# Layer 1's reciprocals by a ScalarE guess and one Newton step, and logarithm and exponential of the heads' sums at two places

**Profiler page.** How to read it: one execution, slowest core, us unless ns; L and a number is a source line. 1 busy time by engine, 2 the same in 40 slices (tenths; PEclk the granted TensorE clock), 3 DMA queues, 4 the chain that set the end, 5 groups by cost and what they waited for, 6 DMA issues and landing times.

```text
span 4059.8 us, 51297 instructions
## 1 busy us (share of the span) xinstructions
PE 3845.4 (95%) x19892; PEld 2112.4 (52%) x19892; DVE 2527.1 (62%) x3730; ACT 2098.9 (52%) x3377; POOL 429.5 (11%) x330
## 2 busy tenths in 40 slices
PE   3899999999999999999999999999999999999987
PEld 3446464464645546464464645546464464645534
DVE  2765766657666565766657666565766657666534
ACT  1254655546465454655546455454655546455463
POOL 2110202001020110201001020110202001020000
PEclk9799999999999999999999999999999999999998
DMA  2211201112020211101112021211101111021100
GB/s 66 61 32 45 50 22 42 32 45 50 22 53 22 63 32 45 50 22 42 32 45 50 22 51 24 63 32 45 50 22 42 32 45 50 22 51 25 52 1 11
DMA packets 55202, 158.54 MB, mean 39 GB/s; under 512 B 14800, under 2 KB 17584, under 8 KB 54960
## 3 DMA queue, kind: packets, MB, share of 16 engines
q1 hardware_dynamic: 54960, 155.26, 14.5%
HBM read 36.91 MB, written 16.78 MB: 13 GB/s over the span
## 4 chain that ended last, share of the span: by engine, by line
PE 81%; DVE 10%; ACT 4%; issue 2%; POOL 1%; DMA 0%; SPq 0%; ACTq 0%; DVEq 0%
PE lin L561 13%; PE lin L672 12%; PE lin L675 10%; PE lin L650 10%; PE maxp L614 10%; PE lin L694 9%; DVE mx L1156 6%; PE lin L614 4%; PE maxp L561 3%; PE lin L813 3%; PE lin L580 2%; ACT pr L902 2%; PE lin L658 2%; DVE sq L1135 1%; PE maxp L622 1%
## 5 line engine op out<-in xcount | busy, mean ns | idle before, releaser
L902 ACT ACTIVATE pr<-lin 128x512 f32<-128x512 f32 x2048 | 1075.3, 602 | 799.9 <-PE lin L650 797.5
L1156 DVE TENSOR_REDUCE mx<-maxp 128x1 f32<-128x512 f32 x1680 | 1103.3, 684 | 516.8 <-PE maxp L614 513.2
L650 PE MATMUL lin<-qs,ks 97*128 97x512 f32 x2048 | 779.9, 428 | 64.5 <-ACT pr L902 59.2
L614 PE MATMUL maxp<-ks,qs 96*128 96x512 f32 x1680 | 731.4, 456 | 36.9 <-DVE mx L1156 29.9
L1156 DVE TENSOR_REDUCE mx<-lin 128x1 f32<-128x512 f32 x624 | 425.0, 681 | 218.2 <-PE lin L614 215.9
L650 PEld LDWEIGHTS lin<-qs,ks 97*128 97x128 f32 x2048 | 383.8, 190 | 331.4 <-ACT pr L902 212.4
L672 PE MATMUL lin<-pr,vals 128*32 128x512 f32 x4096 | 549.1, 608 | 0.0
L675 PE MATMUL lin<-pr,ones 128*32 128x512 f32 x4096 | 539.5, 599 | 0.0
L614 PEld LDWEIGHTS maxp<-ks,qs 96*128 96x128 f32 x1680 | 322.9, 196 | 411.0 <-DVE mx L1156 313.1
L561 PE MATMUL lin<-act,w_s 128*128 128x512 f32 x1536 | 377.6, 400 | 3.4 <-DVE act L1228 3.4
L561 PEld LDWEIGHTS lin<-act,w_s 128*128 128x128 f32 x1536 | 287.9, 188 | 82.0 <-issue 13.1
(11 more groups left out here) (145 smaller groups left out, 3936.6 us busy)
## 6 DMA issues: line engine op xcount, KB each, us to landing
qs<-xc SPq DMA_DIRECT2D x192, 128.0 KB, 2.4
ks<-y SPq DMA_DIRECT2D x192, 128.0 KB, 2.4
qs<-act SPq DMA_DIRECT2D x192, 128.0 KB, 2.3
ks<-act SPq DMA_DIRECT2D x192, 128.0 KB, 2.4
xc<-in_x SPq DMA_DIRECT2D x16, 1024.0 KB, 5.0
xin<-in_x SPq DMA_DIRECT2D x16, 1024.0 KB, 7.1
out_y<-y SPq DMA_DIRECT2D x32, 512.0 KB, 2.8
xc<-in_w SPq DMA_DIRECT2D x2, 512.0 KB, 4.6
```

Source lines behind the costliest of these rows:

```text
L614: last = pe.matmul(bank, q[:, t * P:t * P + P], k[:, columns(n)], start=True, stop=True)
L650: pe.matmul(score_banks[unit % 3], ks[0:NEG + 1, h, kt * P:kt * P + P], qs[0:NEG + 1, h, columns(n)], start=True, stop=True).then_inc(scor ...
L902: nc.scalar.activation(probabilities(unit), score_banks[unit % 3], ACT.Exp, scale=SCALE).then_inc(exp_done, 1)
L1156: V.tensor_reduce(mx[:, n, item:item + 1], bank, AX.X, ALU.max).then_inc(ring_read, 1)
```

**Old kernel.**

- time, median of 3 runs: 4064.27 us (4063.75 to 4064.32)
- profiled execution: time: 4061.78 us
- profiled execution: span: 4059.8 us
- mean granted TensorE clock: 0.978
- TensorE matmul busy: 3845.4 us, 95%
- VectorE busy: 2527.1 us, 62%
- ScalarE busy: 2098.9 us, 52%
- GpSimd busy: 429.5 us, 11%
- share of the chain that ended last: PE 81%, DVE 10%, ACT 4%, issue 2%

**Task.**

```python
# layer 0, 8 heads of 32, on 16 images
attn = jax.nn.softmax(jnp.einsum('bhqd,bhkd->bhqk', q, k) * HEAD_DIM ** (-0.5), axis=-1)
out = jnp.einsum('bhqk,bhkd->bhqd', attn, v)
y = x_flat + out.transpose(0, 2, 1, 3).reshape(b, s, INNER) @ w_proj.T + b_proj
y = y + jax.nn.relu(layer_norm(y, g2, beta2) @ w1.T + b1) @ w2.T + b2
# layer 1, one head of 32 over 1024 positions
logits = jnp.einsum('bcq,bck->bqk', f, g)
x0 = jnp.einsum('bck,bqk->bcq', h, jax.nn.softmax(logits, axis=-1))
return (jnp.einsum('bcn,oc->bon', x0, wv) + bv[:, None]) * gamma[0] + x
```

**Patch.** Layer 1: VectorE's four reciprocals (64 partitions x 128 each) of the sums d are replaced. ScalarE computes a guess g = exp(-ln d) of all 512 columns after the fourth exponential of step 0. VectorE computes e = d*g and then (e - 2)*g, which is minus the reciprocal, in step 1, and each quotient is multiplied by -1 along with it. The two quotients of x0 stay in step 2.

Layer 0: the logarithm and the exponential of the sums, which stood back to back at one place, stand at two places with two of the step's exponentials between them. For heads 4 to 7 of the first query half the logarithm moves from step 24 to the start of step 25 (where nothing lies between the two), the exponential from step 24 into step 25, the three Newton and quotient operations of VectorE from step 25 to step 26, ScalarE's rounded copy from the middle to the end of step 26, and the low part from step 26 to step 27.

```diff
--- before.py
+++ after.py
@@ -118,15 +118,15 @@
 
 
 
-    PREVIOUS = {1: [("x0 reciprocal", i, 0) for i in range(3)],
-                2: [("x0 reciprocal", 3, 0)] + [("x0", n, 0) for n in range(NCH)], 4: [("x0 lo", 0, 0)]}
+    PREVIOUS = {1: [("x0 reciprocal", i, 0) for i in range(2)],
+                2: [("x0", n, 0) for n in range(NCH)], 4: [("x0 lo", 0, 0)]}
     OUT = [("out", m, n) for m in range(CT) for n in range(NCH)]
     NEXT_NORM = {10: [("lo", 0, 0)], 14: [("lo", 0, 1)]}
     QUOTIENTS = {11: [("quotient", 0, 0, 0)], 12: [("quotient", 0, 0, 1)],
                  13: [("quotient", 0, 0, 2)], 15: [("heads", 0, 0)],
                  18: [("quotient", 0, 1, 0), ("quotient", 0, 1, 1)],
                  19: [("quotient", 0, 1, 2)], 20: [("heads", 0, 1)],
-                 25: [("quotient", 1, 0, i) for i in range(3)], 26: [("heads", 1, 0)],
+                 26: [("quotient", 1, 0, i) for i in range(3)], 27: [("heads", 1, 0)],
                  31: [("scale", 1, 0, i) for i in range(3)]}
 
     def loop_segments(more, previous):
@@ -302,6 +302,8 @@
         fg_half = sem("fg_half")
         fg_hi = sem("fg_hi")
         fg_stacked = sem("fg_stacked")
+        x0_log = sem("x0_log")
+        x0_guess = sem("x0_guess")
         x0_recip = sem("x0_recip")
         x0_ready = sem("x0_ready")
         x0_hi = sem("x0_hi")
@@ -886,6 +888,14 @@
                 sc.wait_ge(pv_done, it * PV)
                 nc.scalar.copy(att_copy, att_o).then_inc(att_copied, 1)
 
+            def x0_first_guess(it):
+
+                rows = slice(NCH * DH, 2 * NCH * DH)
+                sc.wait_ge(att_copied, it)
+                nc.scalar.activation(x0_recips[rows], att_copy[rows], ACT.Ln).then_inc(x0_log, 1)
+                sc.wait_ge(x0_log, it)
+                nc.scalar.activation(x0_recips[rows], x0_recips[rows], ACT.Exp, scale=-1.0).then_inc(x0_guess, 1)
+
             def x0_split_hi(it, copy):
 
                 sc.wait_ge(x0_ready, it * NCH)
@@ -915,13 +925,17 @@
                     sc.wait_ge(heads_ready, it * 4 + 2 * g + n)
                 nc.scalar.copy(sq[:, :, 0:CH], lin[:, 2, :, :]).then_inc(sums_copied, 1)
 
-            def den_recip(it, g, n):
+            def den_log_of(it, g, n):
 
                 k = it * 4 + 2 * g + n
                 sc.wait_ge(sums_copied, k + 1)
                 if g + n == 0:
                     sc.wait_ge(y_free, it * CT * DMA + 1)
                 nc.scalar.activation(guess(g, n), den, ACT.Ln).then_inc(den_log, 1)
+
+            def den_exp(it, g, n):
+
+                k = it * 4 + 2 * g + n
                 sc.wait_ge(den_log, k + 1)
                 nc.scalar.activation(guess(g, n), guess(g, n), ACT.Exp, scale=-1.0).then_inc(den_guess, 1)
 
@@ -942,6 +956,8 @@
                 if pl.previous:
                     if when == (0, 1):
                         copy_att(it)
+                    elif when == (0, 2):
+                        x0_first_guess(it)
                     elif when in ((3, 1), (3, 2)):
                         x0_split_hi(it, at - 1)
 
@@ -963,13 +979,16 @@
                     elif at == 0 and s in (12, 14, 15, 16):
                         qk0_evac(pl, it, *QK0[(12, 14, 15, 16).index(s)])
 
-                for (g, n), copy_at, guess_at, split_at in (((0, 0), KT, (KT + 2, 1), (KT + 6, 1)),
-                                                            ((0, 1), STEPS, (STEPS + 1, 1), (STEPS + 4, 1)),
-                                                            ((1, 0), STEPS + KT, (STEPS + KT, 2), (STEPS + KT + 2, 1))):
-                    if when == (copy_at, 2):
+                for (g, n), copy_at, log_at, exp_at, split_at in (
+                        ((0, 0), (KT, 2), (KT + 2, 1), (KT + 2, 2), (KT + 6, 1)),
+                        ((0, 1), (STEPS, 2), (STEPS + 1, 1), (STEPS + 1, 2), (STEPS + 4, 1)),
+                        ((1, 0), (STEPS + KT, 2), (STEPS + KT + 1, 0), (STEPS + KT + 1, 1), (STEPS + KT + 2, 2))):
+                    if when == copy_at:
                         sums_copy(it, g, n)
-                    if when == guess_at:
-                        den_recip(it, g, n)
+                    elif when == log_at:
+                        den_log_of(it, g, n)
+                    elif when == exp_at:
+                        den_exp(it, g, n)
                     elif when == split_at:
                         quot_split(it, g, n)
 
@@ -1005,7 +1024,8 @@
                     beside(pl, it, s, 2)
                 sums_copy(it, 1, 1)
                 norm_hi(pl, it, 1, 0)
-                den_recip(it, 1, 1)
+                den_log_of(it, 1, 1)
+                den_exp(it, 1, 1)
                 if pl.more:
                     vals_evac(pl, it, 0)
                 quot_split(it, 1, 1)
@@ -1055,6 +1075,7 @@
                 image(LOOP, it)
             image(LAST, IMGS - 1)
             copy_att(IMGS)
+            x0_first_guess(IMGS)
             for copy in range(2):
                 x0_split_hi(IMGS, copy)
 
@@ -1102,9 +1123,10 @@
             def ring(pl, it, segment, part=0, parts=1, beside=()):
 
                 uses = [pl.segments[segment][i] for i in split_evenly(len(pl.segments[segment]), parts, part)]
-                if not uses:
+                if not uses or uses[0][0] == "proj":
                     for work in beside:
                         other(pl, it, *work)
+                    beside = ()
                 for place, use in enumerate(uses):
                     take(pl, it, use)
                     for i, work in enumerate(beside):
@@ -1130,14 +1152,20 @@
 
 
             def x0_reciprocal(it, part):
-                ve.wait_ge(att_copied, it)
-                cols = slice(part * P, (part + 1) * P)
-                V.reciprocal(x0_recips[0:NCH * DH, cols], att_copy[NCH * DH:2 * NCH * DH, cols]).then_inc(x0_recip, 1)
+                sums, log_guess = att_copy[NCH * DH:2 * NCH * DH], x0_recips[NCH * DH:2 * NCH * DH]
+                if part == 0:
+                    ve.wait_ge(x0_guess, it)
+                    V.tensor_tensor(sums, sums, log_guess, ALU.mult).then_inc(x0_recip, 1)
+                else:
+                    ve.wait_ge(x0_recip, it * 2 - 1)
+                    V.scalar_tensor_tensor(out=x0_recips[0:NCH * DH], in0=sums, scalar=-2.0, in1=log_guess, op0=ALU.add,
+                                           op1=ALU.mult).then_inc(x0_recip, 1)
 
             def x0_quotient(it, n):
-                ve.wait_ge(x0_recip, it * 4)
+                ve.wait_ge(x0_recip, it * 2)
                 rows = slice(n * DH, n * DH + DH)
-                V.tensor_tensor(x0[:, n, :], att_copy[rows], x0_recips[rows], ALU.mult).then_inc(x0_ready, 1)
+                V.scalar_tensor_tensor(out=x0[:, n, :], in0=att_copy[rows], scalar=-1.0, in1=x0_recips[rows], op0=ALU.mult,
+                                       op1=ALU.mult).then_inc(x0_ready, 1)
 
             def x0_lo(it):
                 ve.wait_ge(x0_hi, it * 2)
```

**Estimate beforehand.** The prediction took TensorE, busy 95% of the span, to set the pace almost everywhere, so only its waits could pay. Its terms summed as 4064 - 14 - 5 = 4045 us, range 4032 to 4060.

**After the run.** Change in run time: -0.49%.

The changed kernel takes 4047.68 us (median of 10 runs, 4039.1 to 4056.58) against 4064.3 us of the kernel before (10 runs, 4060.5 to 4073.77). The ratio is 0.9951, with a 95% interval of 0.9942 to 0.996: faster by 0.49%. The runs of one kernel differ by up to 17 us, and where the granted clock is lower the time is longer: the changed kernel's run of 4039.1 us had 0.984, that of 4056.58 us had 0.976. Within its ten runs, and within 21 later ones of the kernel before, 0.001 less clock goes with about 2 us more. The median clock of those runs is 0.9815 after and 0.975 before; by that slope, as an estimate, 12 to 14 of the 17 us would be the clock.

What follows compares the result with a forecast made beforehand.

Steps and rivals of the forecast that it cites:

- Layer 1's reciprocals: Head of an image: two Newton operations replace VectorE's four reciprocals; TensorE 0.9 us earlier, 14 us over 15 images and program's end.
- the walk along the ring: Following TensorE's score banks through an image's first steps: TensorE 0.9 us earlier by step 3, where it stays bound by itself.
- The price of ScalarE's logarithm and exponential: Step 0, inside ScalarE's six exponentials: two operations of 0.63 us push the product with the values back about 1.1 us.
- The return: By step 3 of an image: TensorE regains the 1.1 us delay and gets 0.9 us ahead, 2.0 us.
- The work lifted from VectorE: Head of an image: two operations of about 0.68 us replace 3.8 us of reciprocals, relieving VectorE of 2.4 us.
- The tail: End of the program: about the same gain as at an image's head, 0.9 us, counted within the 14 us.
- Heads 4 to 7: Layer 0, steps 25 to 27: shorter wait gives 0.55 us, later quotient costs 0.25; net 0.3 for 16 images, 5 us.
- The late quotient: Step 26, between four maxima: ready about 2234.6 instead of 2232.0 us, ScalarE waits before step 27's exponentials; costs TensorE 0.25 us.
- The splits for heads 0 to 3: Layer 0, logarithm and exponential of these heads set apart: changes nothing, since TensorE does not wait there.

**Why the time came out as predicted, and the step in it that failed.**

**The main cause.** About 5 of the 17 us gained are shorter waits; the rest is TensorE's clock. In the kernel before, TensorE idled 1.59 us in step 25 behind ScalarE's copy, logarithm and exponential of the sums of heads 4 to 7, and in 7 of 16 images the records show the granted clock down behind it (0.64 of full speed over 764 to 768 us, where eight products took 1.95 us instead of 1.04). Such a stretch at the lower level, 1.2 GHz, is called a fall here. Moving the exponential behind two others shortened that wait to 0.91 us, and no image of the profiled execution has a fall in step 25 any more: steps 24 to 28 became 1.8 to 2.2 us shorter in those seven images and 0.24 us in the other nine, 15.4 us in all, of which some 11.6 us are the falls. The rest of the program became 2.3 us longer, which leaves the 13.1 us by which the profiled spans differ. That the idling brings the fall was shown by filling the wait with repeated score products: in the kernel before, all seven falls in step 25 went, at unchanged waits on the path. That the shorter wait keeps the fall away, and not a lucky place in time, is shown by the four measured kernels that have it: in their images 1 to 15 no fall follows it in 60 cases, 38 of which lie in that part of the clock records' raster (explained below) in which all 20 falls behind the longer wait lie. In the last image, where it is 1.39 us, one follows in three of the four.

**The number agreed by luck.** The terms came to 19 us and the kernel gained 17, but no term of the sum held the clock, and the waits, which are what the terms priced, gave about 5.

**Layer 1's reciprocals, said to give 0.9 us in each of 15 images, 14 us: failed.** The step that failed is the walk along the ring that put TensorE 0.9 us ahead by step 3. At full clock it is 0.09 us. Both its halves were mis-sized. The price of ScalarE's logarithm and exponential was taken as 1.1 us and is 1.45 us (step 1 from 4.39 to 5.84 us): TensorE's last score product of the step waits 1.21 us for an exponential queued behind the pair. The return was taken as 2.0 us (0.9 and the 1.1) and is 1.54 us (step 3 from 6.27 to 4.73 us): no wait of TensorE is left in that step, so no more could come back. The work lifted from VectorE was also taken too large, as 2.4 us: at the program's end four reciprocals in a row took 3.38 us, not 3.8, and the two operations in their place end 1.4 us after they start, which makes 2.0 us. With the pair left out, so that x0 has no meaning, the kernel took 4027.0 us instead of 4047.7, or 1.4 us less in each of 15 images, and step 1 was back at 4.41 us while step 3 stayed at 4.73. VectorE's part did what it was to do, and ScalarE's took it back. The tail, said to give about the same 0.9 us, gave 0.6: TensorE's last wait for x0 went from 9.0 to 8.4 us. The Trainium skill, page "VectorE: DVE Perf Modes", section "First, the fixed hardware budget", says that VectorE's reciprocal divides iteratively with a repeat count of 8; the trace agrees in kind, with 0.94 us for 128 columns where a multiplication of 512 columns takes 0.69.

**Heads 4 to 7, said to give 0.55 us on the wait, to cost 0.25 us behind the later quotient, net 0.3 us: right in kind.** Measured are 0.67 us less in step 25 and 0.43 us more in step 27, net 0.24, or 4 us in all where 5 were said. The late quotient ended in step 26 as described, and ScalarE waited 2.13 us for it. The splits for heads 0 to 3 changed nothing, as said: their steps are within 0.02 us.

**What was missing: the clock.** Without the layer 0 part the layer 1 part alone took 4091.1 us, 0.63% slower than the kernel before, though at full clock step 3 gives back all that step 1 loses: the clock fell in step 1 of 15 images, behind the new wait of 1.21 us, and in step 25 of 13. With those two waits filled with repeated products the same kernel took 4055.3 us. So the same part is worth almost nothing on the waits, costs 25 us with the falls, and with both waits filled (which also removes the falls that the kernel before has in step 25) it is 15 us faster than that kernel.

**The two parts don't add.** Alone they give +25 us and -5 us against the kernel before measured beside them, together -17. The profiled executions show where this comes from in part. The layer 0 part alone also makes steps 24 to 28 shorter, by 13.8 us, but four images then have a fall in step 3 and the stretch behind step 28 grows by 9.9 us. With the layer 1 part in, step 3 has no wait and none of the five measured kernels that have that part has a fall there. The layer 1 part alone brings a wait of 1.21 us in step 1, and a fall follows it in 15 of 15 images, in the changed kernel in 2 of 15. What separates these is where the wait lies on the raster on which the records of the granted clock change level: over both kernels, the 17 cases with a fall start step 1 at shares 0.73 to 1 and 0 to 0.25 between two points of the raster, the 13 without at 0.36 to 0.52. That the changed kernel's waits mostly lie where no fall follows is nothing that the change aimed at; its ten runs (4039 to 4057 us) and the five of the other (4089 to 4096 us) keep apart, so it is no accident of one run. The wait is needed for the fall in step 1, as filling shows. That its place decides is read from these cases; no run moved a wait in time and nothing else. Why the stretch behind step 28 has 27 us at the lower level in the changed kernel and 78 us with the layer 0 part alone (images 1 to 15 together) is open.

The Trainium skill, page "TensorE: Matmul & The Clock Gate", section "What's actually happening", says of the two levels that "the default state is throttled, and activity releases the throttle", and that the observation runs freely and does not start anew with the kernel. The filled kernels agree with the first. With the second agrees that the same wait is followed by a fall at some places of the raster and not at others, 17 and 13 cases for the wait of 1.21 us.

**What to carry to other kernels.**

Before work is moved from the engine that holds the chain to another, look at what that engine is doing at the very place: a pair of 0.63 us operations inside an unbroken run of exponentials cost 1.45 us, nearly as much as the faster reciprocal saved. The saving itself is bounded by the time that the waiting engine loses there (1.54 us), not by the work removed (2.0 us). On a kernel whose TensorE is 95% busy, price a wait of a microsecond or more twice, as the wait and as the 1.0 to 1.7 us that the clock took behind it in the images that fell. Compare step lengths and granted clock image by image before crediting a change, and do not take the gain of one part from a run of that part alone: here falls moved to other places.

**What the runs showed of the hardware.**

- A wait of TensorE of 1.21 us, with smaller gaps ahead of it in the same step and the one before, was followed by a fall of the granted clock from 2.4 to 1.2 GHz (0.58 of full speed over the 4 us behind it) in all 15 images of one kernel that have the wait, and in 2 of 15 of another.
- Whether a fall follows the same wait goes with where it lies on the raster on which the clock records change level: for the wait of 1.21 us the shares of 17 falls (0.73 to 0.25, over the raster point) and of 13 cases without (0.36 to 0.52) do not overlap, and neither do those of the wait of 1.59 us (20 and 12 cases).
- A wait of 0.91 us in the same place as that of 1.59 us was followed by no fall in 60 images of four kernels, at any place on the raster.
- Redundant matmuls made a kernel 36 us faster, 4091.1 to 4055.3 us, with no step on its path shorter at full clock.
- Falls taken away in one place came back in part in others: with step 25 filled, those in step 3 went from one to four, and of 11.3 us gained in steps 24 to 28 of the profiled execution 3.1 were left in its span (4059.8 to 4056.8 us).
